# An expert, attention and pattern kernel: the expert steps of a chunk begin five steps before its pass

## The diff under test

The expert steps of chunk k+1 now run in steps 14 to 18 of pass k (expert steps 0 to 4), and its expert steps 5 to 18 in steps 0 to 13 of pass k+1. A stretch of steps 14 to 18 that holds experts alone is put ahead of pass 0, and the loop leaves its last pass to a call of its own. The shared experts' result is added at step 14, and the combination and the moments stand at the end of step 18 of pass k. All attention steps lie one step earlier, the tables of `choose` and of the pattern products are new (R0 has five rounds in place of two), and the loads and stores of the queue of SyncE move with them.

```diff
-        R0 = {17: (0, 1), 18: (1, 2)}
-        R1 = {0: (2, 5), 1: (5, 8), 2: (8, 10), 3: (10, 13), 4: (13, 16)}
-        R2 = {5: (0, 5), 6: (5, 9), 7: (9, 14), 8: (14, 18), 9: (18, 23), 10: (23, 28), 11: (28, 32)}
-        R3 = {12: (0, 2), 13: (2, 5), 14: (5, 7), 15: (7, 10), 16: (10, 13), 17: (13, 16)}
-        S2 = {3: (0, 1), 5: (2, 3)}
-        SE = {7: (0, 1), 9: (2, 3)}
-        S3 = {11: (0, 1), 13: (2, 3)}
-        S4 = {16: (0, 1), 18: (2, 3)}
-        IN, QKV, TURN, SC, OUT, FIN, S1 = 2, 3, 5, 6, 12, 14, 15
+        R0 = {16: (0, 1), 17: (1, 4), 18: (4, 5)}
+        R1 = {0: (5, 8), 1: (8, 11), 2: (11, 13), 3: (13, 16)}
+        R2 = {4: (0, 5), 5: (5, 9), 6: (9, 13), 7: (13, 17), 8: (17, 21), 9: (21, 26), 10: (26, 32)}
+        R3 = {11: (0, 3), 12: (3, 5), 13: (5, 8), 14: (8, 11), 15: (11, 14), 16: (14, 16)}
+        S2 = {2: (0, 1), 5: (2, 3)}
+        SE = {6: (0, 1), 9: (2, 3)}
+        S3 = {10: (0, 1), 12: (2, 3)}
+        S4 = {15: (0, 1), 18: (2, 3)}
+        IN, QKV, TURN, SC, OUT, FIN, S1 = 1, 2, 4, 5, 11, 13, 14
+        FIRST = 14
+
+        def expert_step(k, more, s):
+            if s < FIRST:
+                return k, s + S + 1 - FIRST
+            return (0 if k is None else k + 1) if more else None, s - FIRST
...
 # SyncE
-                    if s == 1 and f is not None:
-                        store(f)
+                    if s == 8 and f is not None:
+                        store(f)
...
-                    if s == 11 and more_rows:
+                    if s == 13 and more_rows:
                         router_rows(k + 2)
...
 # TensorE, and ScalarE in the same way
-            def one_pass(k, a, f):
-                if k is not None:
-                    turn_rows(k, 0)
-                    turn_rows(k, 1)
-                for s in range(S + 1):
-                    if k is not None and s < S:
-                        hidden(k, s)
+            def one_pass(k, a, f, more, begin=0):
+                for s in range(begin, S + 1):
+                    ke, e = expert_step(k, more, s)
+                    if ke is not None and e == 0:
+                        turn_rows(ke, 0)
+                        turn_rows(ke, 1)
+                    if ke is not None and e < S:
+                        hidden(ke, e)
...
-            one_pass(0, None, None)
+            one_pass(None, None, None, True, FIRST)
+            one_pass(0, None, None, True)
             pe.wait_ge(sm["c_in"], ONE + 16 * 11)
-            one_pass(1, 0, None)
-            with pe.Fori(2, G) as k:
-                one_pass(k, k - 1, k - 2)
-            one_pass(None, G - 1, G - 2)
-            one_pass(None, None, G - 1)
+            one_pass(1, 0, None, True)
+            with pe.Fori(2, G - 1) as k:
+                one_pass(k, k - 1, k - 2, True)
+            one_pass(G - 1, G - 2, G - 3, False)
+            one_pass(None, G - 1, G - 2, False)
+            one_pass(None, None, G - 1, False)
...
 # VectorE
                 for s in range(S + 1):
+                    if k is not None and s == FIRST:
+                        add_shared(k)
...
-                    if a is not None and s == IN - 1:
-                        combine(a)
-                        attn_first(a)
...
-                    if k is not None and s == S:
-                        add_shared(k)
                     if f is not None and s in S4:
                         finish(f, S4[s][1])
+                    if k is not None and s == S:
+                        combine(k)
+                        attn_first(k)
```

More of the change, by code:

```diff
@@ L1585, in one_pass @@
                         patterns_first(f, s)
-                    if k is not None and s:
-                        expert_out(k, s - 1, 0)
+                    if ke is not None and e:
+                        expert_out(ke, e - 1, 0)
                     if f is not None:
@@ L1592, in one_pass @@
                             input_acts(a, (2, 3))
[L1593 to L1596, removed]
+                    if ke is not None and e:
+                        expert_out(ke, e - 1, 1)
+                    if ke is not None and e + 2 < RS:
+                        turn_rows(ke, e + 2)
                     if f is not None:
@@ L1793, in patterns, with one_pass @@
                     turn_chosen(2, t, N_OUT)
[L1795 to L1806, removed]
+            def one_pass(k, a, f, more, begin=0):
+                for s in range(begin, S + 1):
+                    ke, e = expert_step(k, more, s)
+                    if ke is not None:
+                        if e == 0:
+                            keep_rows(ke, 0)
+                        if 2 <= e < RS + 2:
+                            keep_results(ke, e - 2)
+                        if e + 1 < RS:
+                            keep_rows(ke, e + 1)
+                        if e < S:
+                            hidden(ke, e)
+                        if 2 <= e < RS + 2:
+                            store_results(ke, e - 2)
                     if a is not None and s == TURN + 1:
@@ L1814, in _ @@
             act.wait_ge(keep["w_in"], 16 * keep["w_loads"])
-            one_pass(0, None, None)
+            one_pass(None, None, None, True, FIRST)
+            one_pass(0, None, None, True)
             act.wait_ge(sm["c_in"], ONE + 16 * 11)
             act.wait_ge(sm["gbk_done"], ONE + 2)
[L1818 to L1822, removed]
+            one_pass(1, 0, None, True)
+            with act.Fori(2, G - 1) as k:
+                one_pass(k, k - 1, k - 2, True)
+            one_pass(G - 1, G - 2, G - 3, False)
+            one_pass(None, G - 1, G - 2, False)
+            one_pass(None, None, G - 1, False)
         @block.vector
```

## What the kernel has to compute

```python
# experts of layer 0: 4 of 16 for each token, and 2 shared ones for all
top_v, top_i = top_k(softmax(x @ gate_w.T), 4)
routed = sum_e combine[:, e] * (gelu(x @ re_w1[e] + re_b1[e]) @ re_w2[e] + re_b2[e])
h = h + routed + mean_j mlp(x, se_w1[j], se_w2[j])
# attention of layer 1: 8 heads of 16
xn = layernorm(h); q, k, v = silu(xn) @ w_q + b_q, ...; q, k = ln(q), ln(k)
h = h + silu(softmax(q k^T) v) @ w_o + b_o
# patterns of layer 1
a = gelu(layernorm(h) @ input_patterns.T);  a = a where among its 64 largest of 512, else 0
p = gelu(a @ process_input_weights.T);      w = softmax over its 128 largest of 256
o = gelu((w @ process_values) @ oiw.T);     o = o where among its 64 largest of 512, else 0
h = h + o @ output_patterns
```

## The kernel as it stood

| what | value |
|---|---|
| median of 3 runs | 4491.02 us (4483.49 to 4503.14) |
| the profiled execution: its own time, its span | 4491.56 us, 4489.4 us |
| TensorE (PE) busy | 3215.3 us, 72% |
| VectorE (DVE) busy | 3180.4 us, 71% |
| ScalarE (ACT) busy | 2106.5 us, 47% |
| GpSimd (POOL) busy | 846.7 us, 19% |
| granted TensorE clock, mean | 0.839 of full |
| DVE MATCH_REPLACE8 and MAX8 of `choose` | 984.3 and 929.6 us |

### Profiler output for the unedited kernel

The page is one execution under the profiler, slowest core; times in us unless marked ns, Lnnn a source line. Parts: engine busy times, 40 slices in busy tenths (PEclk is TensorE's granted clock), DMA queues, the critical chain, the costliest instruction groups (busy, mean ns, idle before and its releaser), DMA issues. The chain is left out here.

```text
span 4489.4 us, 82707 instructions
## 1 busy us (share of the span) xinstructions
PE 3215.3 (72%) x21496; PEld 2736.2 (61%) x21496; DVE 3180.4 (71%) x9361; ACT 2106.5 (47%) x6246; POOL 846.7 (19%) x1104
## 2 busy tenths in 40 slices
PE   1399999654876868678686867778686866868553
PEld 0278887653765666657575766667576765757431
DVE  5377778353016878777877778787787878887898
ACT  3265457120554645546364554636364554636211
POOL 7211111011223031111203121111303111110100
PEclk9899999775988879788888888888888978888655
DMA  2733323641743434334334333334343433433000
GB/s 88 322 107 115 108 91 108 203 147 49 230 141 127 126 108 133 108 110 128 109 120 128 116 115 122 116 107 124 119 127 107 126 108 118 126 105 102 13 3 3
DMA packets 295817, 523.23 MB, mean 117 GB/s; under 512 B 33051, under 2 KB 170671, under 8 KB 291311
## 3 DMA queue, kind: packets, MB, share of 16 engines
q1 hardware_dynamic: 204463, 410.45, 29.0%
q0 software_dynamic: 21056, 71.35, 4.6%
q10 hardware_dynamic: 69888, 36.72, 2.8%
HBM read 398.84 MB, written 119.54 MB: 115 GB/s over the span
## 5 line engine op out<-in xcount | busy, mean ns | idle before, releaser
L1931 DVE MATCH_REPLACE8 tow_work<-tow_best,tow_work 128x256 f32<-128x256 f32 (+1 forms) x1856 | 984.3, 538 | 0.0
L1925 DVE MAX8 tow_best<-tow_work 128x8 f32<-128x256 f32 (+1 forms) x1856 | 929.6, 542 | 37.5 <-issue 37.5
L1658 ACT ACTIVATE tow_hid<-tow_ps_h,tow_wr 128x128 f32<-128x128 f32 x1984 | 547.9, 379 | 292.2 <-PE tow_ps_h L1362 291.1
L1362 PE MATMUL tow_ps_h<-tow_xs_t,tow_wr 128*128 128x128 f32 x3968 | 624.9, 322 | 27.2 <-ACT tow_xs_t L1631 12.9
L1362 PEld LDWEIGHTS tow_ps_h<-tow_xs_t,tow_wr 128*128 128x128 f32 x3968 | 583.8, 232 | 76.1 <-issue 44.3
L1381 PE MATMUL tow_ps_y<-tow_wr,tow_hid 128*128 128x128 f32 x3968 | 541.5, 291 | 0.0
L1381 PEld LDWEIGHTS tow_ps_y<-tow_wr,tow_hid 128*128 128x128 f32 x3968 | 514.1, 206 | 15.6 <-issue 15.3
L1273 POOL DMA_INDIRECT tow_yg<-scr_xs,tow_pos_g x256 | 252.0, 984 | 663.3 <-DMA scr_xs<-tow_ys 588.6
L1492 PE MATMUL tow_ps_x<-ident,tow_chosen 128*128 128x128 f32 x640 | 123.3, 314 | 242.4 <-DVE tow_chosen L1947 213.1
L1758 ACT COPY tow_ch_t<-tow_ps_x 128x512 f32<-128x512 f32 (+1 forms) x192 | 99.8, 520 | 396.6 <-PE tow_ps_x L1492 393.2
L1260 POOL DMA_INDIRECT scr_xs<-tow_xr,tow_pos_s x256 | 255.1, 996 | 102.2 <-issue 76.8
(11 more groups left out here) (241 smaller groups left out, 6521.1 us busy)
## 6 DMA issues: line engine op xcount, KB each, us to landing
tow_wr<-in_wr SPq DMA_DIRECT2D x496, 514.0 KB, 4.4
att_rel_v<-in_pv SPq DMA_DIRECT2D x128, 256.0 KB, 3.0
scr_xs<-att_zeros POOLq DMA_DIRECT2D x16, 1984.0 KB, 42.7
tow_xs<-scr_xs SPq DMA_DIRECT2D x240, 128.0 KB, 4.8
scr_xs<-tow_ys ACTq DMA_DIRECT2D x240, 128.0 KB, 1.9
att_xg<-scr_xt SPq DMA_DIRECT2D x64, 256.0 KB, 2.7
scr_o<-att_o_t SPq DMA_DIRECT2D x16, 1024.0 KB, 4.9
mix_og<-scr_o SPq DMA_DIRECT2D x16, 1024.0 KB, 6.7
```

Source lines behind the costliest of these rows:

```text
L1362: last = mm(ps_h[n % 2][:, col(c)], wr[:, s % WB, j, col(c)], xs_t[:, s % 2, col(j)], start=True, stop=True)
L1658: last = nc.scalar.activation(hid[:, s % 2, c, j * P:(j + 1) * P], ps_h[n % 2][:, c * P:(c + 1) * P], ACT.Gelu, bias=wr[:, s % WB, j, 2 * ...
L1925: nc.vector.max(best[:, b, :], src[b]).then_inc(sm["found"], 1)
L1931: nc.vector.match_replace(work[:, b, 0:width], best[:, b, :], src[b], GONE).then_inc(sm["cleared"], 1)
```

## Measured

The changed kernel takes 4234.92 us (median of 4 runs, 4223.4 to 4239.5), the kernel before 4493.1 us in the same comparison (4483.49 to 4503.14).

What follows compares the result with a forecast made beforehand. In steady passes of 196.8 us no engine was taken as full; TensorE and VectorE wait for each other. Sum: 4491 - 145 (passes) + 25 (filling) = about 4370 us, range 4290 to 4490 us.

Steps and rivals of the forecast that it cites:

- TensorE stands 21 us at the turn of a pass because VectorE combines late: Turn of a pass: TensorE waits 21.06 us for the attention input's Silu, as VectorE combines only after the choice's first rounds.
- 8.6 us a pass for this term: Before the bias of q, k and v: VectorE's wait of 8.60 us a pass was expected to go.
- TensorE's stop would shrink to 7 us: Turn of a pass: two expert steps cover about 8 of 15.1 us, shrinking TensorE's stop from 21 to about 7 us.
- the wait for the shared experts, taken as 4.4 us a pass: Shared experts: the 4.4 us wait a pass should go in part, with five lighter expert steps before the turn.
- part of the saving would come back where the attention binds TensorE: Attention steps: scores' wait untouched, 192.6 us over 16 chunks, so part of VectorE's 8.6 to 13 us saved a pass returns.
- 8.6 to 13 us a pass, counted 9 to 10: Steady passes: VectorE saves 8.6 to 13 us each; 9 to 10 counted over 15 passes, about 145 us.
- five expert steps alone would cost 35 us of filling: Before pass 1: five expert steps alone cost about 35 us; some 10 us come back in the last expert pass.
- the time could end slower because VectorE waits in the attention for all that was saved: Attention steps: VectorE loses all savings there while the filling stays, giving 4526 us; chance of slower by over 0.5% was 0.12.

## Looking back

### Why the time came out below the forecast

**The main cause.** The change made the kernel 258 us faster because VectorE's idle time in 14 steady passes fell by 238 us, at unchanged work (busy 2190.7 and 2186.5 us): by 117.3 us at the bias of q, k and v, 69.7 at the attention's scores and 19.7 at the shared experts' sum, which are waits for TensorE, and by 27.2 us at the output activations of the patterns, a wait for ScalarE. Three parts did it, and no one of them is the cause alone. Measured as single steps on the way from the kernel before to the changed one: the new tables, with the combination at the end of step 0, brought it from 4493 to 4503 us down to 4421.91; the expert steps five ahead to 4340.85; the combination at the end of step 18 to 4234.92. On another way the same expert steps, put alone into the old tables, cost 2.15%, and the new tables, put alone into the old kernel with the early combination (4381.41 us), cost 40 us. The order is part of the result, and the shares are not a property of the parts.

**That TensorE stands 21 us at the turn of a pass because VectorE combines late, behind rounds of the choice: right.** With the combination one step earlier, and nothing else changed, the old kernel took 4381.41 us, 121 us less, the wait before the bias of q, k and v fell from 118.9 us in 14 passes to 0.6, and TensorE's stop at the turn from 20.4 to 12.7 us a pass. With the combination alone put back in the changed kernel it took 4340.85 us, 106 us more, that wait came back with 107.6 us, and TensorE stood 210.0 us at the turn instead of 36.0. The forecast's 8.6 us a pass for this term was right (117.3 us in 14 passes, 8.4 each). The Trainium skill says in "PSUM — Partial Sum Buffer" (Engine vs sequencer instructions) that VectorE's queue is strictly first in, first out, and that matmuls start in program order. The traces agree: six rounds stood ahead of a combination whose gather had been issued to the end 13 us earlier, and TensorE stood at the transpose for 21.06 us with later expert steps behind it.

**That TensorE's stop would shrink to 7 us: right in kind, too careful in size.** In 14 passes it fell from 286.2 to 36.0 us, 2.6 us a pass. Part of it moved: ahead of the first expert product of a pass TensorE stood 4.32 us in the turn that was read, with no releaser in the profile, 49.3 us in 14 passes (24.4 at the like place before).

**That the wait for the shared experts, taken as 4.4 us a pass, would go in part: right.** It fell from 51.6 to 31.9 us in 14 passes, 1.4 us a pass.

**That part of the saving would come back where the attention binds TensorE, as the wait for the scores is untouched: wrong, and one of the two steps that failed.** The forecast had VectorE save 8.6 to 13 us a pass, counted 9 to 10, and put the new tables at nothing. The passes became 17 us shorter: 8.4 at the bias, 1.4 at the shared experts' sum, and 5.0 at the scores and 1.9 at the output activations, which the forecast did not have. The wait for the scores fell from 150.2 to 80.5 us, and that for the output activations, 27.2 us, went. The tables did that: the scores waited 149.7 us with the combination moved alone, 79.2 us with the new tables and the expert steps unmoved, 169.6 us with all but the tables changed. With the old tables TensorE stood in step 5 for values that VectorE had chosen only one step earlier (6.2 us in each pass, 87 us in 14 passes before), and the attention's transposes and scores stood behind that product. The new tables put the transposes one step ahead of it, and this made most of the difference at the scores: with the old rounds of the choice but the attention's steps of the changed kernel, TensorE stood at that product for 4.3 us a pass again, its waits for chosen values came to 159.3 us (7.2 in the changed kernel), and the scores waited 102.2 us. The new rounds, five of the first choice ahead of the turn, end the choice sooner. What they are worth is known less well: with the old ones put back the kernel took 4383.45 us, 149 us more, but that kernel also has a stop of 5.2 to 6.2 us in step 2 that neither the kernel before nor the changed one has.

**That five expert steps alone would cost 35 us of filling, of which 10 come back: wrong, the other step.** They cost nothing: the first combination began at 1239.2 us, against 1241.4 before. It waited for the gather of the first chunk in both kernels, about 21 us after the shared experts' sum, and the steps that now run ahead of the attention ran on TensorE in that wait, where it had stood 22.27 us before and now stood 2.48. So the forecast added work to the path that fell into an idle stretch. Start and end together gained 3.6 us where 25 had been counted as lost, 29 us of the miss; the 15 passes gained 255.8 us where 145 had been counted, the other 111 (by the spans of the profiled executions).

**That the time could end slower because VectorE waits in the attention for all that was saved: it did not happen, but the mechanism is there.** With all of the change but the tables the kernel took 4475.17 us. The wait at the bias was gone (2.1 us), and the values waited 184.5 us instead of 124.7, the scores 169.6 instead of 150.2 and the attention's sum 39.9 instead of 6.4. For the values the reason is the load of TensorE: with the expert steps five ahead in the old tables the shared experts' hidden layer (5.33 us) fell ahead of the last values product, where a routed step of 1.95 us had been, and the wait for these last values grew from 0.78 us to 4.79 (to 5.49 with the expert steps moved alone). What kept the change from this was the attention, one step earlier: in the pass that was read VectorE took the last values at 2575.32, and the shared experts began at 2583.56, in step 11.

**What the five expert steps do.** In the new tables they are worth 81 us, and it is one wait: without them VectorE stood 86.1 us for gathered rows at the combination. They should also be what lets the combination stand ahead of the turn without a wait, as in the kernel before GpSimd issued its last gather only after step 18 (at 2583.5 us, the last pattern output being at 2577.1). That is argued and not shown; such a kernel was not tried.

What stays open: S4 was moved together with the rounds, and the two were not parted; nor is there a kernel that has the old rounds without the stop in step 2. Nor was the kernel before tried with the new tables and the best place for its combination.

### What to carry to other kernels

Where engines run a fixed interleaved order, look for the operation that starts a chain through several engines, and put it ahead of work that nobody waits for; one line moved was worth 121 us here. When one stage of such a pipeline is shifted, list what its heaviest steps now fall beside: the same shift cost 2% in the old tables and gained nearly 2% in the new. Price the tables too: here a product one step behind the choice that feeds it stopped TensorE for 6.2 us in each pass, and what stood behind it in the same queue came late. And before a longer filling is charged, look at what the engines wait for in it. The Trainium skill advises in "Perfetto Trace Analysis" (Optimization Strategy) to take the gaps of the engine to be optimized, find what ends them, and make that start sooner. The traces agree, if the gaps of both engines are read: TensorE's stop of 21.06 us and VectorE's 8.60 us before the bias had one origin, the start of the combination.

### What was not expected of the hardware

Nothing in the durations: in all eight kernels a replacement of the choice over 512 values took 676 or 677 ns on average, and an issue of the gather 0.97 to 1.00 us. TensorE's granted clock was 0.50 from 2600 to 2610 us before, where it stood idle at the turn, and 0.62 in the like stretch after (2466 to 2476); 16 expert products that began at 2472.51, behind 4.32 us of idle time, took 3.77 us, and 16 of the same kind that began at 2479.35 took 1.95 us. The first stand near the lower of its two levels, 1.2 GHz, the second at the upper, 2.4 GHz. The Trainium skill ("TensorE: Matmul & The Clock Gate", What's actually happening) describes the lower one as the state of an engine that has been idle, and the traces agree. It carried little: TensorE's busy time in the 14 passes was 2071.3 us before and 2068.9 after.
